# Middle batches as straight code, reciprocals spread by a copy and two transposes, and a new timetable

## What was changed

The middle section is played six times as straight code. The reciprocals, which TensorE spread by four products with a broadcast stationary operand (two instructions each), are now spread by a ScalarE copy into `rden`, and two 128x128 transposes bring them to PSUM. `rden` has one buffer. The scheduler gets other lengths for S and PV, a ScalarE part in DE, a handover of DE that looks one PV back in place of two, other latencies, and new wished times for all steps; `diffs` shares memory with `pick`.

```diff
-        "S": f"T{.25 + .17 * (2 * i // H + 1)}", "M": f"V{.13 + .133 * w}", "X": f"A{.28 + .107 * w}", "T": f"T{.109 * w}",
-        "Tr": f"A{.05 + .107 * w}/V{.065 + .133 * w}", "PV": f"T{.55 + .43 * (i * PG // H + 1)}",
-
-        "NL": "V.08 A.1", "DE": "V.42", "RB": "A.3", "OE": "V.3",
+        "S": f"T{(.5, .56, .78, 1.02)[min(2 * i // H, TT - 1)]}", "M": f"V{.13 + .133 * w}", "X": f"A{.28 + .107 * w}", "T": f"T{.109 * w}",
+        "Tr": f"A{.05 + .107 * w}/V{.065 + .133 * w}", "PV": f"T{.43 + .43 * (i * PG // H + 1)}",
+
+        "NL": "V.08 A.1", "DE": "V.42 A.32", "RB": "A.3", "OE": "V.3",
...
-        "DE": [("NL", i), ("X", i * PG + PG - 1)] + back("PV", i, 2, GROUPS),
+        "DE": [("NL", i), ("X", i * PG + PG - 1)] + back("PV", i, 1, GROUPS),
...
-        "D": (143919, -31906, -58751, -50406, 336212, -118307, 83439, 220330, 77458, 76498,),
+        "D": (-197775, -78315, 88751, -183605, -177723, -201374, 87668, 311731, -109791, 22474,),
...
-    return 200 if a == "T" else 260 if b == "T" else 130
+    return 200 if a == "T" else 160 if b == "T" else 60
...
-            with eng.Fori(1, NB - 1) as b:
+            for b in range(1, NB - 1):
                 play(Section(plan, b, start, before, b - 1))
...
-        diffs = sb("diffs", [P, TT, NE + 2])
...
+        diffs = pick.rearrange("p k t e -> p (k t e)")[:, 0:TT * (NE + 2)].rearrange("p (t e) -> p t e", t=TT)
...
+        rden = sb("rden", [P, 2, P])
...
+            def reciprocals_spread(sec, q, g):
+                at = g % 2 * PG
+                act.wait_ge(den_ready, done(q * GROUPS, g))
+                act.wait_ge(pv_done, earlier1(q * GROUPS, g, 1))
+                act.activation(rden[:, :, :].rearrange("p c (r d) -> p c r d", r=2),
+                               den[:, 1, at:at + PG].rearrange("p (r c o) -> p c r o", c=2, o=1)
+                               .broadcast_to([P, 2, 2, DH]), ACT.Copy).then_inc(rden_ready, 1)
+
...
-                pe.wait_ge(den_ready, done(q * GROUPS, i))
-                at = i % 2 * PG
+                pe.wait_ge(rden_ready, done(q * GROUPS, i))
                 for c in range(2):
-                    for r in range(2):
-                        head = at + 2 * r + c
-                        mm = pe.matmul(attn_out[r * DH:(r + 1) * DH, (2 + c) * P:(3 + c) * P],
-                                       den[:, 1, head:head + 1].broadcast_to([P, DH]), ident[:, :], start=True, stop=True,
-                                       tile_position=(0, r * DH))
+                    mm = pe.transpose(attn_out[:, (2 + c) * P:(3 + c) * P], rden[:, c, :], ident[:, :])
                 mm.then_inc(pv_done, 1)
```

More of the change, by code:

```diff
@@ L221 @@
     {
[6 rows of a table removed]
[L228 to L258, removed]
-    },
-    {
[L261 to L265, removed]
[8 rows of a table removed]
[L274 to L284, removed]
[10 rows of a table removed]
[L295 to L310, removed]
[19 rows of a table removed]
-        "WNr": (45588, 65407, 136454,),
-        "WO": (46125, 84884, 136554,),
-        "WOr": (58307, 85904, 137416,),
[10 rows of a table removed]
-        "XQr": (53834, 95742, 147036,),
-        "XT": (2872,),
-        "XTr": (7942,),
-    },
@@ L347 @@
-    {
-        "D": (152256, 179515, -33924, -13102, 321267, -175899, 281539, -105973, 259541, 234357,),
-        "DE": (-155270, 42924, -172607, 3803, 112003, 41214, -64786, -37866, 137094, 179041, 271394, -94424, -161694,
-               290403, 137368, 120640,),
-        "DN": (300582, -12415, 7434, -175957,),
-        "DNr": (38249, 129357, 330929, 100364,),
[8 rows of a table removed]
-        "HTr": (-8608, -84306, 162355, -89814,),
-        "KEEP": (13648, -64785, -104290, 48720,),
-        "KN": (456133,),
-        "KT": (-177774,),
-        "KTr": (364868,),
-        "KV": (356660,),
-        "KVr": (-64307,),
-        "KX": (119382,),
-        "LN": (153332,),
-        "LN2": (117034, -7134, -2040, 131389,),
-        "LNX": (49292,),
[10 rows of a table removed]
-        "NTr": (149882, 277449,),
-        "OE": (130694, 123022, 441909, 453116, 208944, -98712, 426176, 164043, 239707, -54197, 242482, 145840, 127886,
-               3072, -175816, -81613,),
-        "PV": (141692, -115991, 254829, -114681, 232829, -90554, 160893, -9161, 177187, 308278, 305684, 308097, 96773,
-               138498, 297105, 333908,),
-        "Q": (-175478, 87452, 345038, 310445,),
-        "QT": (-102565, -8110, 192642, 37507, 45283, 99341, -73570, 430157,),
-        "QTr": (-106459, 128943, 131472, -81938, 157098, 77544, 26933, 307428,),
-        "Qc": (187299, 238720, -67056, -17367,),
-        "Qe": (350577, 122580, 368466, 201511,),
-        "Qr": (127319, 21966, 113985, -113597,),
-        "Qs": (443887, 259991, -59015, -2571,),
-        "RB": (-91154, -228090, 116985, 17925, 16988, 243966, 453778, -4575, 2180, -42041, -87841, 168013, 113677,
-               260523, 119240, -72587,),
-        "RT": (-90421,),
-        "RTr": (5804,),
[21 rows of a table removed]
-        "WNr": (267131, 187985, 460424, -51385,),
-        "WO": (-75160, 136744, 199539, 452925,),
-        "WOr": (-113193, 48177, 177222, -87395,),
[12 rows of a table removed]
-        "XQr": (-55035, -80805, -49225, 373781,),
-        "XT": (-9780,),
-        "XTr": (321454,),
-    },
@@ L438 @@
-    {
-        "DE": (57526, -23047, -93352, 223248, 95359, 56035, -155546, 22860, 106557, -15073, 302425, 55452, -108213,
-               38313, 202579, -14512,),
-        "DN": (114122, 32298, 93406, 254509,),
-        "DNr": (-83149, 228041, 187682, -143026,),
[5 rows of a table removed]
-        "HTr": (15604, -78485, -21092, 38387,),
-        "KEEP": (-14862, 36867, -43116, -5235,),
[15 rows of a table removed]
-        "QTr": (190420, 193281, -109351, -18293, -102421, 140807,),
[24 rows of a table removed]
-        "WNr": (274332, 59351, 121776, -45728,),
-        "WO": (13707, -104295, -60280, 33471,),
-        "WOr": (13839, 255354, 45655, 253158,),
[10 rows of a table removed]
-        "XQr": (54787, -82377, 16136, 35177,),
-    },
@@ L505 @@
-    {
-        "DE": (28661,),
-        "DN": (6655,),
-        "DNr": (30001,),
-        "GU": (14100, 18036,),
-        "HF": (20901, 5853, 2671, 29514, 30964, 34747, 25087, 47715, -14071,),
-        "HT": (-16334,),
-        "HTr": (22756,),
-        "LN2": (-8321,),
-        "NL": (14288,),
-        "OE": (38753,),
-        "PV": (23971,),
-        "RB": (40175,),
-        "SI": (17560, 31456,),
-        "ST": (29414,),
-        "SU": (50792, 11711,),
-        "T": (27260,),
-        "Tr": (7641,),
-        "WN": (35631,),
-        "WNr": (-6168,),
-        "WO": (19223,),
-        "WOr": (33621,),
-        "XF": (11590, 11420, 15539, 40776, 13269, 34302, 20877, 18300, 11943, 11270,),
-        "XQ": (21388,),
-        "XQr": (39999,),
[6 rows of a table added]
@@ new lines @@
+        "KTr": (33200,),
+        "KV": (-165402,),
+        "KVr": (30787,),
+        "KX": (-316924,),
+        "LN": (-14484,),
+        "LNX": (-55368,),
+        "LX": (-219741,),
+        "NT": (81000, -154520,),
+        "NTr": (-243812, 197865,),
+        "Q": (32201,),
+        "QT": (87237, 35259,),
+        "QTr": (86486, 56957,),
+        "Qc": (-276941,),
+        "Qe": (-12702,),
+        "Qr": (26158,),
+        "Qs": (-213420,),
+        "RT": (-69126,),
+        "RTr": (69231,),
@@ new lines @@
+        "RW": (134903,),
+        "WD": (-52539, -73817, 45282,),
+        "WDr": (116951, -225621, 92712,),
+        "WF": (-124376, -76257, 22316, -9394, 78502, -212441, -220072, 132081, 50657, -5508, 23382, -221135, 187637,
+               240579, -53954, 43092, -205952, -75248, 260626, -105090, -179187, -136766, 158680, 131929, -59918,
+               -96626, -115823,),
+        "WM": (-65135, -57186, 168746,),
+        "WMr": (71689, 74792, -243456,),
+        "WT": (-179463, 255394, 122324, 267780, 171777, 52637,),
@@ new lines @@
+        "WTr": (-166687, 101287, -29647, 130870, 61410, 89754,),
+        "XB": (-256689,),
+        "XT": (66621,),
+        "XTr": (164755,),
+    },
+    {
+        "D": (-145243, -128003, 62214, 32114, 250777, 178303, 144350, 60154, -114675, -134483,),
+        "DE": (-163155, -133088, -134471, 293, -134904, -86524, 73123, -67490, 27386, -72038, 215432, 44401, -75831,
+               123393, 182324,),
+        "DN": (-172824, 254585, 127701,),
+        "DNr": (7383, -127008, 160242,),
[8 rows of a table added]
+        "HTr": (64147, 263662, 33146,),
+        "KEEP": (-130676, -98130, 26142, 40458,),
+        "KN": (-125671,),
+        "KT": (105969,),
+        "KTr": (331696,),
+        "KV": (36018,),
+        "KVr": (344308,),
+        "KX": (-38157,),
+        "LN": (232969,),
+        "LN2": (45153, -36920, 398020,),
+        "LNX": (-51772,),
[10 rows of a table added]
+        "NTr": (97825, 111901,),
+        "OE": (-10203, 58765, -205047, 28388, 237967, 188585, 44828, -84768, 58461, 215895, 353134, 116904, 153203,
```

(103 more changed lines are left out.)

## The program it belongs to

```python
q = l2norm(q) * q_scale
k = l2norm(k) * k_scale
sim = jnp.einsum('bhid,bjd->bhij', q, k) * SCALE
sim = sim + attn_bias                      # causal, plus one null key
...
attn = jax.nn.softmax(sim, axis=-1)
out = jnp.einsum('bhij,bjd->bhid', attn, v)
out = out.transpose(0, 2, 1, 3).reshape(b, n, HEADS * DIM_HEAD)
return ln(out @ Wout, g_out)
```

## The kernel as it stood

| | before |
|---|---|
| time, median of 3 | 1815.32 us |
| the profiled execution: time, span | 1812.23 us, 1810.4 us |
| TensorE matmul busy | 1635.8 us, 90% |
| TensorE weight load busy (overlaps) | 1183.9 us, 65% |
| VectorE busy | 1335.4 us, 74% |
| ScalarE busy | 809.5 us, 45% |
| GpSimd busy | 176.1 us, 10% |
| stretch 800 to 1005 us: TensorE, VectorE, ScalarE busy | 197.01, 158.58, 98.48 us |
| granted TensorE clock, 984-988, 988-992, 996-1000 us | 0.90, 0.50, 1.00 |

### Profiler output for the unedited kernel

One profiled execution on the slowest core, in us unless ns is written; L12 is line 12 of the kernel. 1 busy time (PEld: TensorE's weight loads), 2 busy tenths in 40 slices (PEclk: granted clock), 3 DMA queues, 4 the chain that ended last, 5 costly groups with the idle time before them and its releaser, 6 DMA issues.

```text
span 1810.4 us, 32929 instructions
## 1 busy us (share of the span) xinstructions
PE 1635.8 (90%) x10100; PEld 1183.9 (65%) x10100; DVE 1335.4 (74%) x3809; ACT 809.5 (45%) x2164; POOL 176.1 (10%) x149
## 2 busy tenths in 40 slices
PE   3487899999999999989999999989999999998875
PEld 2275677767776767766776767766776767765553
DVE  3595678777787878867777777867777777877763
ACT  1112445454445444544445444545445444555540
POOL 1001100020001100020001100020011100020000
PEclk9699899999999999999999999999999999999997
DMA  6591000000000000000000000000000000000000
GB/s 178 87 136 38 13 1 4 4 16 4 4 4 17 1 4 5 4 17 4 4 4 17 2 4 5 4 17 5 4 4 17 2 4 5 4 4 5 4 4 6
DMA packets 24459, 30.08 MB, mean 17 GB/s; under 512 B 2815, under 2 KB 19239, under 8 KB 24263
## 3 DMA queue, kind: packets, MB, share of 16 engines
q1 hardware_dynamic: 21632, 23.86, 6.0%
q10 hardware_dynamic: 2054, 2.11, 0.4%
q0 software_dynamic: 576, 1.71, 0.3%
HBM read 18.23 MB, written 9.44 MB: 15 GB/s over the span
## 4 chain that ended last, share of the span: by engine, by line
PE 73%; issue 8%; DVE 7%; POOL 2%; ACT 2%; DVEq 0%; POOLq 0%; DMA 0%; ACTq 0%; SPq 0%
PE ring L1516 10%; PE probs_t L1625 9%; PE ring L1676 9%; PE scores L1615 8%; PE attn_out L1637 8%; PE ring L1527 6%; PE ring L1584 6%; PE ring L1659 5%; PE ring L1692 5%; PE attn_out L1645 3%; PE ring L1593 1%; PE ring L1685 1%; POOL sb_qss L1322 1%; ACT sb_late L1425 1%; POOL sb_x_tok L1308 1%
## 5 line engine op out<-in xcount | busy, mean ns | idle before, releaser
L1421 ACT ACTIVATE sb_late<-sb_late,sb_minus_max 128x512 f32<-128x512 f32 (+3 forms) x512 | 283.8, 556 | 160.8 <-DVE sb_minus_max L1908 159.0
L1908 DVE CUSTOM_DVE_ANT_0 sb_late<-scores,sb_toeplitz,sb_null_s 128x512 f32<-128x512 f32 (+3 forms) x512 | 268.1, 547 | 95.6 <-PE scores L1615 70.8
L1425 ACT ACTIVATE sb_late<-probs_t 128x512 f32<-128x512 f32 (+3 forms) x414 | 183.5, 443 | 246.9 <-PE probs_t L1625 221.3
L1625 PE MATMUL probs_t<-sb_ident,sb_late 128*128 128x128 f32 x1280 | 237.9, 284 | 40.7 <-ACT sb_late L1425 20.2
L1625 PEld LDWEIGHTS probs_t<-sb_ident,sb_late 128*128 128x128 f32 x1280 | 152.3, 141 | 122.7 <-issue 84.0
L1637 PE MATMUL attn_out<-sb_late,sb_values 128*64 128x256 f32 x1280 | 166.9, 390 | 9.2 <-ACT sb_late L1425 7.3
L1527 PE MATMUL ring<-sb_down_w,sb_hidT 128*128 128x256 f32 x640 | 153.7, 383 | 5.1 <-DVE sb_hidT L1799 5.1
L1322 POOL TENSOR_TENSOR sb_qss<-sb_qss,sb_minus_half 128x16 f32<-128x16 f32 x32 | 92.9, 2904 | 404.9 <-DVE sb_qss L1877 404.9
L1527 PEld LDWEIGHTS ring<-sb_down_w,sb_hidT 128*128 128x128 f32 x640 | 118.1, 192 | 21.6 <-DVE sb_hidT L1799 7.0
L1584 PE MATMUL ring<-sb_wq_w,sb_xnT 128*128 128x512 f32 x256 | 126.6, 641 | 0.7 <-DVE sb_q_low L1894 0.7
L1375 ACT ACTIVATE sb_hidT<-ring 128x512 f32<-128x512 f32 x80 | 47.9, 598 | 172.1 <-PE ring L1516 172.1
(11 more groups left out here) (242 smaller groups left out, 3042.1 us busy)
## 6 DMA issues: line engine op xcount, KB each, us to landing
bias_rows<-sb_xnT SPq DMA_DIRECT2D x1, 5120.0 KB, 53.9
sb_x_tok<-in_x_dram SPq DMA_DIRECT2D x8, 512.0 KB, 3.4
sb_toeplitz<-bias_rows SPq DMA_DIRECT2D x16, 256.0 KB, 5.0
out_dram<-sb_late SPq DMA_DIRECT2D x32, 128.0 KB, 1.7
sb_down_w<-in_L_cond_w_down_dram POOLq DMA_DIRECT2D x1, 1024.0 KB, 8.5
sb_wq_w<-in_L_cond_Wq_dram ACTq DMA_DIRECT2D x1, 1024.0 KB
sb_wout_w<-in_L_cond_Wout_dram ACTq DMA_DIRECT2D x8, 128.0 KB
sb_stage<-in_L_cond_w_gate_dram SPq DMA_DIRECT2D x2, 512.0 KB, 11.6
```

The source lines that it names most:

```text
L1421: act.activation(prob[:, n % 3, 0:width], prob[:, n % 3, 0:width], ACT.Exp, scale=-1.0, bias=minus_max[:, n:n + 1], accum_out=row_sum[:, n ...
L1425: copy_probs(act, q, n, lambda out, in_: act.activation(out, in_, ACT.Copy))
L1625: mm = pe.transpose(probs_t[:, j * P:(j + 1) * P], prob[:, n % 3, j * P:(j + 1) * P], ident[:, :])
L1908: dve.tensor_tensor_reduce(prob[:, n % 3, 0:width], scores[n % 2][:, 0:width], toeplitz[:, h, SEQ - width:SEQ], -1.0, null_s[:, t % 2, 1, ...
```

## Timing with the edit

Run time went down by 1.7%.

The changed kernel takes 1781.78 us (median of 4, 1781.70 to 1787.02) against 1815.03 us; the ratio is 0.9827, with a 95% interval of 0.9803 to 0.985. So it is 33 us faster, not the 51 us that were forecast.

What follows compares the result with a forecast made beforehand. The prediction took TensorE to bound the kernel where the change acts, and summed 1815 - 27 (loop turns) - 24 (reciprocals), with nothing for the timetable, to 1764 us, range 1743 to 1788 us.

Steps and rivals of the forecast that it cites:

- The bound: Where the change acts, TensorE binds: in the looped stretch busy about 197 of each 205 us, VectorE 158, ScalarE 98.
- The turns of the loop: Five turns between middle batches: each costs 5.7 us of stall and slow stretch, 29 us in all; 27 us taken off.
- The reciprocals: Spreading in 128 groups: two transposes save 0.23 us a group, 29 us; 24 taken, as some groups wait for ScalarE's copy.
- The timetable: New orders of all engines: work moves between places where TensorE is nearly full; counted as nothing, 15 us either way.
- The way to the slower side: TensorE waits for VectorE and ScalarE 7 us more in each of 8 batches: about 1820 us; chance of slower 0.06.

Runs made afterwards that it cites:

- the straight version: The kernel before with its middle batches written out in place of the hardware loop, nothing else changed: 1790.09 us, 0.9836 of the kernel before.

## Review

### Why the prediction came out as it did

The kernel got faster, and 1782 us lies in the range, but 33 us came where 51 were forecast.

The bound. The prediction took TensorE's own stream as what sets the time in the middle batches. That held: taking matmuls and stalls off it shortened the kernel, while 63 us more of ScalarE work left it shorter all the same.

The turns of the loop, forecast at 27 us. With the middle batches written out and nothing else changed, the kernel went from 1818.1 to 1790.1 us: 28.0 us. Reading the slow stretch behind the stall as part of the turn's price was right, as the stalls alone are 15 us. That the number fits so closely is partly luck: the forecast multiplied one turn with a slow stretch by five, and in the profile it read only three of five turns have one, so that they cost about 23 us there. In the changed kernel the loop, put back alone, costs 21 us by the whole times and 28 to 30 us in the traces of the middle batches.

The reciprocals, forecast at 24 us. The mechanism was right and the size was off: on top of the written-out batches, in the old order, they gave 14.6 us, and taking them out of the changed kernel cost about 14 us. The forecast priced the spreading by itself, 0.46 us against 0.23 for two transposes. The product with the values and the spreading together went from 1.89 to 1.72 us, 0.17 us a group, because two transposes hold TensorE for 0.27 us and start 0.10 us later behind the value products than the old ones did. That is 22 us over 128 groups. TensorE's idle time rose by 0.6 us a batch with them, which takes about 5 of the 22; the 2 us that then still miss are not accounted for.

The timetable, the new order of all engines' steps, forecast at nothing, with 15 us either way, because TensorE was already nearly full. This is the step that failed: a new order can add idle time as well as take it away. It cost 11 to 13 us net, and it is the main cause that the gain stopped at 33 us. With the middle batches written out and the old reciprocals kept, the new timetable made the kernel 13.0 us slower (1803.0 against 1790.1 on one chip). With the new reciprocals the version in the old order took 0.9762 of the kernel before and the changed one 0.9822, 11 us more. It is two things with opposite signs. The order of the six middle batches costs 14 to 19 us: with the old middle order alone put back into the changed kernel it took 1763.7 us against 1782.6, 18.9 us less, and part of this is that the clock fell less often in that run; in two traces with about as many slow stretches as each other (four and five) the six batches differ by 14.2 us. The new order of the first batch gives about 8 us back: it takes 180.9 us from its layer norm to the next, against 189.2 us in the version with all the old orders and the same reciprocals. Two runs bear this out: the kernel with the old order in the middle batches alone took 0.9715 of the kernel before, the one with the old order everywhere 0.9762, 8.5 us more, though the clock has a part in this difference too. The sum is then -28 - 15 + 11 = -32 us, against -33 measured.

Why the new middle order is worse. TensorE idles 7.7 us in a batch of it and 5.5 us in one of the old, in three batches of each; over all six it is 10 to 11 us more, in each of two pairs of traces. The waits, read from the traces and not removed one by one, are for small work of VectorE and ScalarE that stands too late in their order: the transposes wait 9.4 us in three batches for ScalarE's copies, against 5.4 us in the old order, and the largest single wait, 1.4 us in each batch, is that of the null transpose for an attention output that VectorE does behind a reduction and the denominators of the next group. The rest of the difference, 4 us in one pair of traces and 10 us in the other, is time in which TensorE streams the same work more slowly. How much of it belongs to the order is open: slow stretches come in both orders, and behind the same 1.4 us wait the 16 matmuls of the product with Wout took 5.30 us in one execution and 3.62 us in another. Which of the new parameters makes the order so (lower latencies, handover, lengths or wished times) stays open too: they were taken back together. The way to the slower side that the prediction named, waits for VectorE and ScalarE with the new order, is the one that acted, with about 2 us a batch of idle time in the middle batches instead of 7 in every batch.

### What to carry to other kernels

A stall of a few microseconds on TensorE should be priced with the slow stretch that may stand behind it; here that took the price of five turns from 15 to 23 us in one profile and to about 28 us in the medians. One turn is not enough to price all of them: count over the whole trace behind how many the clock falls, and count the slow stretches before a difference of a few microseconds is put down to a change. A new static order is a cost of its own and can be measured alone: keep the old order, put the new steps into it, and compare, section by section, because a good section can hide a bad one. For matmuls of another tile shape, price the whole sequence from start to start, not the instructions alone.

### What the runs showed of the hardware

A turn of the hardware loop, with register-valued waits in the body, stopped TensorE for 2.8 to 3.2 us in one order of steps and 3.5 to 4.0 us in another. Behind it the granted clock was 0.50 for a stretch at three of five turns in the one profile and at five of five in the other. Straight code of the same six batches in the old order had no such wait: 2.1 us of "issue" in six waits, none over 0.4 us, was all in them. Instruction traffic did not rise with it (1.38 and 0.53 MB on the two instruction queues of the straight version, 1.59 and 0.81 MB before).

The same instructions in the same order, with the same waits in front, can meet either clock: the old middle order with the new reciprocals had slow stretches in five of six middle batches in one profiled execution and in two of six in another, on another chip, which took 4.8 us less for the six. Within one execution of the changed kernel the 16 matmuls of the product with Wout took 5.30 us in four of the six and 3.62 us in two.
